# Score products of an attention layer moved from 96-row weights to 64x64 tiles of the array

**Profile.** How to read it: one execution, slowest core, us unless ns; L and a number is a source line. 1 busy time by engine, 2 the same in 40 slices (tenths; PEclk the granted TensorE clock), 3 DMA queues, 4 the chain that set the end, 5 groups by cost and what they waited for, 6 DMA issues and landing times. The chain is left out here.

```text
span 594.3 us, 17801 instructions
## 1 busy us (share of the span) xinstructions
PE 495.9 (83%) x5793; PEld 368.5 (62%) x5793; DVE 499.3 (84%) x1239; ACT 405.4 (68%) x878; POOL 347.1 (58%) x360
## 2 busy tenths in 40 slices
PE   2238688999889989999999899999989989889972
PEld 1114466676667667767766667666667767667751
DVE  5857458898789999999999999999999989888753
ACT  3324566776568778777777787777887787666752
POOL 8455343665555666666666666666666666542353
PEclk9999789998789999999999999999999999889985
DMA  2176665454565565566656666665565566553000
GB/s 64 45 180 140 143 145 127 106 122 112 127 153 125 136 146 124 138 136 135 139 141 148 151 151 151 140 146 137 128 131 137 136 135 139 129 126 87 27 19 18
DMA packets 115597, 73.12 MB, mean 123 GB/s; under 512 B 9440, under 2 KB 108256, under 8 KB 115552
## 3 DMA queue, kind: packets, MB, share of 16 engines
q1 hardware_dynamic: 115552, 72.55, 53.0%
HBM read 34.24 MB, written 29.36 MB: 107 GB/s over the span
## 5 line engine op out<-in xcount | busy, mean ns | idle before, releaser
L602 ACT ACTIVATE probs<-ps_t 128x512 f32<-128x512 f32 x320 | 183.1, 594 | 68.0 <-PE ps_t L407 65.2
L841 DVE TENSOR_REDUCE nmax<-ps_s 128x2 f32<-128x512 f32 x256 | 171.8, 681 | 45.9 <-PE ps_s L394 43.1
L382 PE MATMUL ps_s<-k_st,q_st 96*128 96x512 bf16 x256 | 101.5, 397 | 53.1 <-DMA k_st<-scratch 53.0
L399 PE MATMUL ps_t<-q_st,k_st 100*128 100x128 bf16 (+3 forms) x1024 | 128.2, 238 | 0.5 <-DMA q_st<-nmax_t 0.5
L399 PEld LDWEIGHTS ps_t<-q_st,k_st 100*128 100x128 bf16 x1024 | 106.4, 116 | 34.0 <-issue 4.1
L394 PE MATMUL ps_s<-mask_s,ident_b 128*128 128x256 bf16 (+1 forms) x384 | 123.1, 321 | 0.0
L838 DVE TENSOR_REDUCE nmax<-ps_s 128x4 f32<-128x512 f32 x128 | 87.4, 683 | 5.6 <-PE ps_s L394 4.5
L407 PE MATMUL ps_t<-mask_t,ident_b 128*128 128x128 bf16 (+2 forms) x576 | 83.2, 217 | 0.0
L441 PE MATMUL ps_v<-probs,v_st 128*32 128x256 f32 (+3 forms) x2048 | 82.8, 302 | 0.0
L977 POOL TENSOR_TENSOR rot<-qk_b,sin_t 128x512 f32<-128x512 f32 x32 | 41.5, 1296 | 69.7 <-DMA qk_b<-qk_a 69.7
L441 PEld LDWEIGHTS ps_v<-probs,v_st 128*32 128x32 f32 x2048 | 57.3, 109 | 35.0 <-issue 17.5
(11 more groups left out here) (94 smaller groups left out, 934.9 us busy)
## 6 DMA issues: line engine op xcount, KB each, us to landing
scratch<-parts SPq DMA_DIRECT2D x64, 384.0 KB, 5.2
q_st<-scratch SPq DMA_DIRECT2D x64, 192.0 KB
k_st<-scratch SPq DMA_DIRECT2D x64, 192.0 KB
qk_b<-qk_a SPq DMA_DIRECT2D x64, 128.0 KB, 4.1
x_in<-in_L_attn_x SPq DMA_DIRECT2D x32, 128.0 KB, 4.5
x_res<-in_L_attn_x SPq DMA_DIRECT2D x32, 128.0 KB, 4.3
out<-y_out SPq DMA_DIRECT2D x32, 128.0 KB, 3.3
q_st<-nmax_t SPq DMA_DIRECT2D x128, 4.0 KB, 1.8
```

The lines of the kernel that those rows point to most:

```text
L382: nc.tensor.matmul(bank[:, :], q_st[0:SROWS, n.r, p, 128:256], k_st[0:SROWS, n.r, p, :, :, :].rearrange("p s j b -> p (s j b)"), start=Tru ...
L399: nc.tensor.matmul(bank[:, col:col + N - KB * blk], k_st[0:TROWS, n.r, p, :, :, blk].rearrange("p s j -> p (s j)"), q_st[0:TROWS, n.r, p, ...
L602: nc.scalar.activation(probs[:, k, :], ps_t[(10 * n.c + k) % len(ps_t)][:, :], ACT.Exp, scale=1.0 / math.sqrt(DH)).then_inc(probs_ready, 1)
L841: nc.vector.tensor_reduce(cols[:, p + k % 3, :, 1], bank.rearrange("q (s k) -> q s k", s=2), AX.X, ALU.max, negate=True).then_inc(s_used, 1)
```

**Timings so far.**

- time, median of three: 591.21 us
- the profiled execution: 594.3 us span
- TensorE matmuls: 495.9 us busy, 83%, 5793 instructions
- VectorE: 499.3 us, 84%, 1239
- ScalarE: 405.4 us, 68%, 878
- GpSimd: 347.1 us, 58%, 360
- max reductions of the scores (L841, L838): 171.8 and 87.4 us
- exponentials (L602): 183.1 us
- DMA: 73.12 MB in 115597 packets, mean 123 GB/s

**Reference program.**

```python
qkv = (x @ w_qkv).reshape(b, n, 3, 16, 8)          # b = 32, n = 256
q, k = rotate(q, cos, sin), rotate(k, cos, sin)
scores = einsum('bhqd,bhkd->bhqk', q, k) / sqrt(8)
attn = softmax(where(causal, scores, -inf))
x = layernorm(x + (attn @ v) @ w_o)
xd, wd = mx_quantize(x), mx_quantize(w_ffn)        # blocks of 32
out = layernorm(x + xd @ wd.T + bias)
```

**Change tried.** A head's 48 stack rows (50 with the two rows of maxima) now lie in one half of the partitions, the other head of the pair in the other half, and every score product is a 64x64 tile: `tile_position` (64 s, 64 c) has head s of the pair in its rows and pair c of two, four pairs apart, in its columns. Both directions have 10 units of 512 columns per element, and one loop (`units`) issues unit k of both, with the two directions in opposite row halves and both column halves one after the other. The keys keep their natural order. The maxima are reduced in 10 units, four of them in two instructions. SBUF keeps six planes of parts (before 12), and six DMAs write them to the scratch, some of them reading one plane two or three times. ScalarE's three casts that made the copies are gone. The stacks have four buffers in place of three, the maxima come in eight DMAs in place of four, the loop over slots is unrolled, and a small matmul spreads the scales at the start. The weights are permuted for the new order of rows.

```diff
-U = 3
+R = 3
+W = 4
...
-S_UNITS = 12
-X_COLS = ((0, 0), (1, 256), (3, 448))
+UNITS = 10
+PLANES = ((0, 3, 1, 0), (7, 12, 2, 3), (3, 5, 1, 1), (8, 11, 2, 4), (5, 6, 1, 2), (6, 7, 1, 5))
...
+def unit_of(k):
+
+    return (0, 0) if k < 2 else (1 + (k - 2) // 2 % 2, (k - 2) // 4)
+
+
+def score_pieces(k):
+
+    kind, g = unit_of(k)
+    if kind == 0:
+        return [(a, 1, 128 * a, 128) for a in range(4)]
+    if kind == 1:
+        return [(2 * g + j, 3, 256 * j, 256) for j in range(2)]
+    return [piece for j in range(2) for piece in ((2 * g + j, 2, 256 * j, 192), (2 * g + j, 0, 256 * j + 192, 64))]
+
+
+def turned_pieces(k):
+
+    kind, g = unit_of(k)
+    if kind == 0:
+        return [(a, 2, 128 * a, 128) for a in range(4)]
+    if kind == 1:
+        return [(2 * g + j, 0, 256 * j, 256) for j in range(2)]
+    return [piece for j in range(2) for piece in ((2 * g + j, 1, 256 * j + 64, 192), (2 * g + j, 3, 256 * j, 64))]
...
-        parts = sb("parts", [128, U, 2 * TERMS, N], BF16)
-        q_st = sb("q_st", [128, U, PAIRS, N], BF16)
-        k_st = sb("k_st", [128, U, PAIRS, 2, KB, NKB], BF16)
-        v_st = sb("v_st", [128, U, NKB, PAIRS, 32])
-        nmax = sb("nmax", [128, U, 2 * PAIRS * TILES])
-        nmax_p = sb("nmax_p", [128, 2, 2 * PAIRS * TILES], BF16)
-        nmax_t = sb("nmax_t", [64, U, 128], BF16)
-        probs = sb("probs", [128, 10, 512])
+        parts = sb("parts", [128, R, 6, N], BF16)
+        q_st = sb("q_st", [128, W, PAIRS, N], BF16)
+        k_st = sb("k_st", [128, W, PAIRS, N], BF16)
+        v_st = sb("v_st", [128, R, NKB, PAIRS, 32])
+        nmax = sb("nmax", [128, R, PAIRS * NKB])
+        nmax_p = sb("nmax_p", [128, 2, PAIRS * NKB], BF16)
+        nmax_t = sb("nmax_t", [64, R, 128], BF16)
+        probs_a = sb("probs_a", [128, R, 2, 512])
+        probs_x = sb("probs_x", [128, UNITS - 2, 512])
...
                 n = b + 3
                 if n.here:
-                    if n.after(U):
-                        sp.wait_ge(s_stk[n.r], split_old)
-                    sp.wait_ge(copies1, copied_value)
-                    sp.wait_ge(copies2, split_value)
-                    sp.wait_ge(part3, split_value)
-                    for half in range(2):
-                        rows = slice(64 * half, 64 * half + 64)
-                        sp.dma_start(scratch[n.r, :, rows, :].rearrange("t p n -> p t n"),
-                                     parts[rows, n.r, :, :]).then_inc(s_scr[n.r], 16)
+                    if n.after(R):
+                        sp.wait_ge(s_stk[n.r], n.turn(64, 0))
+                    sp.wait_ge(part2, n.count(1, 1))
+                    sp.wait_ge(part3, n.count(1, 1))
+                    for first, last, step, of in PLANES:
+                        sp.dma_start(scratch[n.r, first:last:step, :, :
+                                             ].rearrange("t p n -> p t n"),
+                                     parts[:, n.r, of:of + 1, :].broadcast_to([128, len(range(first, last, step)), N])
+                                     ).then_inc(s_scr[n.r], 16)
                 n = b + 1
                 if n.here:
-                    sp.wait_ge(max_ready, max_value)
-                    for k in range(4):
-                        row = q_st[SROWS + k:SROWS + k + 1, n.r, :, :].rearrange("p a (t n) -> p (a t) n", t=TILES)
-                        sp.dma_start(row, nmax_t[16 * k:16 * k + 16, n.r, :]).then_inc(s_mrow[n.r], 16)
+                    sp.wait_ge(max_ready, n.count(1, 1))
+                    for part in range(2):
+                        for s in range(2):
+                            p, first = 64 * s + SROWS + part, 32 * part + 16 * s
+                            for c in range(2):
+                                sp.dma_start(q_st[p:p + 1, n.w, 4 * c:4 * c + 4, :].rearrange("p a (b q) -> p (a b) q", b=NKB),
+                                             nmax_t[first:first + 16, n.r, KB * c:KB * c + KB]
+                                             ).then_inc(s_mrow[n.r], 16)
                 n = b + 3
                 if n.here:
-                    sp.wait_ge(s_scr[n.r], written)
-                    if n.after(U):
-                        sp.wait_ge(t_made, t_old)
+                    sp.wait_ge(s_scr[n.r], n.turn(16 * len(PLANES), 16 * len(PLANES)))
+                    if n.after(W):
+                        sp.wait_ge(t_made, n.count(UNITS, UNITS - UNITS * W))
...
-            s_units = []
-            for p in range(0, PAIRS, 2):
-                s_units += [(1, p), (1, p + 1), (0, p)]
-
-            def score_unit(n, k):
-
-                tile, p = s_units[k]
-                bank = ps_s[k % len(ps_s)]
-                if n.after(1) or k >= len(ps_s):
-                    pe.wait_ge(s_used, n.count(S_UNITS, k + 1 - len(ps_s)))
-                if k == 0:
-                    pe.wait_ge(consts_ready, 1)
-                    if n.fixed and n.c == 0:
-                        nc.tensor.transpose(ps_o[:, 0:128], xd[:, 0, :], ident).then_inc(wf_turned, 1)
-                    arrived(pe, s_stk, n, 4)
-                if tile == 1:
-                    nc.tensor.matmul(bank[:, :], q_st[0:SROWS, n.r, p, 128:256],
-                                     k_st[0:SROWS, n.r, p, :, :, :].rearrange("p s j b -> p (s j b)"),
-                                     start=True, stop=True)
-                    o = bank[:, :].rearrange("q (k b) -> q k b", b=NKB)[:, :, 2:4]
-                    m = mask_s[:, :, :, :].rearrange("q s j b -> q (s j) b")
+            def eye(s):
+
+                return ident_b[64 * s:64 * s + 64, 64 * s:64 * s + 64]
+
+            def score_piece(n, k, i, c):
+
+                s, bank = k % 2, ps_s[(UNITS * n.c + k) % len(ps_s)]
+                a, b, col, w = score_pieces(k)[i]
+                rows = slice(64 * s, 64 * s + SROWS)
+                nc.tensor.matmul(bank[64 * c:64 * c + 64, col:col + w], q_st[rows, n.w, 4 * c + a, KB * b:KB * b + KB],
+                                 k_st[rows, n.w, 4 * c + a, 0:w], start=(i == 0), stop=True,
+                                 tile_position=(64 * s, 64 * c), skip_group_check=True)
+
+            def score_mask(n, k, c):
+
+                s, bank, kind = k % 2, ps_s[(UNITS * n.c + k) % len(ps_s)], unit_of(k)[0]
+                o, m = bank[64 * c:64 * c + 64, :], mask_s[64 * s:64 * s + 64, :]
+                if kind == 0:
+                    o, m = o.rearrange("q (a k) -> q a k", a=4)[:, :, KB:2 * KB], m.unsqueeze(1).broadcast_to([64, 4, KB])
+                elif kind == 1:
+                    o, m = o.rearrange("q (a k) -> q a k", a=2)[:, :, 3 * KB:], m.unsqueeze(1).broadcast_to([64, 2, KB])
                 else:
-                    for j in range(2):
-                        nc.tensor.matmul(bank[:, 256 * j:256 * j + 256], q_st[0:SROWS, n.r, p + j, 0:128],
-                                         k_st[0:SROWS, n.r, p + j, :, :, 0:2].rearrange("p s j b -> p (s j) b"),
-                                         start=(j == 0), stop=True, skip_group_check=True)
-                    o = bank[:, :].rearrange("q (a k) -> q a k", a=2)
-                    m = mask_s[:, :, :, :].rearrange("q s j b -> q (s j b)").unsqueeze(1).broadcast_to([128, 2, 256])
-                nc.tensor.matmul(o, ident_b[:, :], m, start=False, stop=True, skip_group_check=True).then_inc(s_made, 1)
-
-            def t_block(n, bank, col, p, blk):
-
-
-                nc.tensor.matmul(bank[:, col:col + N - KB * blk],
-                                 k_st[0:TROWS, n.r, p, :, :, blk].rearrange("p s j -> p (s j)"),
-                                 q_st[0:TROWS, n.r, p, KB * blk:N], start=(col == 0), stop=True,
-                                 skip_group_check=True)
-
-            def t_mask(bank, first, blocks, step):
-
-                o = bank[:, first:first + blocks * step].rearrange("p (i c) -> p i c", c=step)[:, :, 0:KB]
-                return nc.tensor.matmul(o, ident_b[:, :], mask_t[:, :].unsqueeze(1).broadcast_to([128, blocks, KB]),
-                                        start=False, stop=True, skip_group_check=True)
-
-            def t_unit(n, k):
-
-                bank = ps_t[(10 * n.c + k) % len(ps_t)]
-                if n.after(1) or k >= len(ps_t):
-                    pe.wait_ge(probs_ready, n.count(10, k + 1 - len(ps_t)))
-                if k == 0:
-                    arrived(pe, s_mrow, n, 4)
-                if k % 5 == 0:
-                    for j in range(4):
-                        t_block(n, bank, 128 * j, 4 * (k // 5) + j, 2)
-                    t_mask(bank, 0, 4, 128).then_inc(t_made, 1)
+                    o = o.rearrange("q (a b k) -> q a b k", a=2, k=KB)[:, :, 2:4, :]
+                    m = m.unsqueeze(1).unsqueeze(1).broadcast_to([64, 2, 2, KB])
+                return nc.tensor.matmul(o, eye(s), m, start=False, stop=True, tile_position=(64 * s, 64 * c),
+                                        skip_group_check=True)
+
+            def turned_piece(n, k, i, c):
+
```

(178 more changed lines are left out.)

210 lines of the change are left out of this document (82 added, 128 removed).

**Forecast.** VectorE was taken to set the pace at 14.9 us per element with small waits. Some 27 steady elements times 1.5 us give 40 us, the start perhaps 3: 591 - 43 = 548 us, range 528 to 573.

**After the run.** New time over old: 1.2025, so slower.

The changed kernel takes 709.88 us (median of four, 707.25 to 715.7), the kernel before 589.48 us in the same comparison: ratio 1.2025, interval 1.1957 to 1.2093. It is a fifth slower, where 548 us were forecast. Single executions of one kernel can come out a few per cent slow, so every ratio leaves such executions out, and the two numbers in brackets behind a ratio are its 95% interval. The profiled execution took 710.58 us with a span of 708.8.

The account below looks back on a forecast made before the run.

Parts of the forecast that it names:

- the fourth stack buffer should remove most of the 1.5 us wait: TensorE's wait for the stacks from the scratch, 1.5 us per element, would mostly go with a fourth stack buffer.
- the 14.9 us that were forecast for the whole element: Steady time per element: VectorE at about 14.7 us sets the pace, 14.9 with small waits.
- Less work for TensorE on the scores: TensorE's 168 small products and masks per element: 3 us if tiles overlap perfectly, 6.7 at 0.04 us each; 7.6 before.
- The reductions: VectorE's maxima per element: six of 0.68 us and four pairs of 0.82 us, 7.4 us instead of 8.2.
- VectorE as the fullest engine: VectorE at about 14.7 us per element sets the pace; TensorE needs at most about 14 us.
- The way to the other side: 64-row tiles on TensorE not overlapping, 0.08 us per product: 20.5 us per element, about 700 us; slower at all: 0.06.

**Why the prediction was wrong.**

- **The main cause.** An element now takes 20.5 us in place of 16.1, because one circle of waits between TensorE and the in-order DMA queue of SyncE got longer. In it TensorE works from its first unit that needs the next stacks to the transposing of the row maxima; SyncE's queue then issues the DMAs of the maxima and behind them the four reads of the next stacks, which TensorE waits for. Two pieces grew in the round that was followed. The maxima go in eight DMAs in place of four: 6.03 us of issuing against 3.38. And TensorE now has more work, at a lower clock, between that unit and the transposing: 6.08 us against 1.84. Against this stands a wait of 2.5 us in the queue that went away. With the maxima in four DMAs and nothing else changed, the kernel took 610.09 us and not 709.88; with the stack reads issued ahead of the maxima alone 623.28; with both 568.26, 3.1% under the kernel before. So fewer issues and the reads ahead of the maxima take back 142 us, more than the 120 that were lost, and the rest of the change, taken together, is a gain. In the two kernels with four DMAs the maxima stand beside other query columns, so they show times only.

- **The failed step: "the fourth stack buffer should remove most of the 1.5 us wait".** The wait of TensorE for the stacks was read as one for a free buffer, and for the kernel before that holds: its queue stood 30.1 us in 12 waits, just ahead of the stack reads, for the products that free a buffer. With four buffers that wait is gone from the queue. But the wait of TensorE grew from 1.5 to 6.3 us per element (88.2 us in 14 waits), since the reads still stand behind the maxima, and the maxima now come later and take longer to issue. The forecast priced TensorE, VectorE and ScalarE and put the queue of SyncE at nothing: it issues some 16 us of DMAs per element after the change (3.4 to 4.3 for the writes, 6.0 for the maxima, 3.3 for the stacks, 3.0 for the rest), more than the 14.9 us that were forecast for the whole element. The memory traffic was not at fault: the DMA share fell from 0.63 to 0.46. The Trainium skill says in "DMA: Bandwidth & Descriptors", "Anatomy of one DMA — SWDGE (gpsimd) path", that a semaphore wait of a DMA is done by the sequencer that issues it, before dispatch. The queue here is SyncE's, and its trace agrees: the first stack read was issued at 400.64 us, 0.10 us behind the last of the maxima, though the writes to the scratch had been issued by 390.77.

- **Not every DMA more is a loss.** Cutting the six writes to the scratch to two, 2 to 3 us fewer of issuing, left the time at 709.28 us, because the queue only waited longer for the maxima, 6.6 us in place of 4.8. And cutting the four DMAs of the maxima of the old kernel into eight cost that kernel 603.91 - 588.78 = 15 us, not 100, because its queue had 2.5 us of waiting behind them.

- **A term that was missing: the clock.** The forecast counted products at the pace of a busy TensorE. After 6.47 us of idleness the granted clock, as a fraction of 2.4 GHz, was 0.56 in the next 6 us, close to the level of 1.2 GHz, and this piece of work leads to the maxima. With 24 products per element that nobody needs put into the wait, the clock was 1.00 there, the piece took 3.74 us in place of 6.08, and the kernel 654.15 us: 2.1 us of each round came from the lower clock. A shorter wait helped as well: in one round with four DMAs of maxima TensorE idled for 3.10 us, and the piece took 3.74 us at a clock of 1.00. The Trainium skill, "TensorE: Matmul & The Clock Gate", "Part 1: The HAM clock gate", says "the default state is throttled, and activity releases the throttle"; the 0.56 after the idle stretch and the 1.00 after a busy one agree.

- **What was right.** Less work for TensorE on the scores: the ten pairs of units, one of each direction, took some 4.9 us in one slot, the first two of them 0.8 us each at the lower clock and the others 0.4 to 0.5, inside the 3 to 6.7 us that were forecast, against 7.6 before. The reductions: 0.549 + 0.278 us for a split pair, 0.82 forecast. VectorE as the fullest engine: with four DMAs and the reads first it was busy 91% of the time at 15.5 us per element, 14.9 forecast, and this kernel took 568.26 us. That lies inside the forecast range of 528 to 573, but it is another kernel than the one that was forecast. The way to the other side that the forecast named, tiles that do not overlap at 0.08 us per product, is not what happened; that its 700 us came near the measured time is chance.

- **What stays open.** The stack reads ahead of the maxima gave 87 us where 33 were expected. The wait for the landing of the scratch writes was 1.4 us and not 2.9 us per element, which explains 40 us of the missing 54; how the rest divides between shorter issues and the clock was not tried. No run put the first unit back to its old place behind the value product, which would take some 2 us of work at full clock (3.74 - 1.84) out of the circle, and none took the 64x64 tiles alone without the new DMAs. What the 15 us of the old kernel with eight DMAs consist of was not followed.

**What to carry to other kernels.**

List the issues of a DMA queue with their lengths like those of an engine, and follow each wait in it to what stands behind: a DMA that waits for a late result holds back every prefetch that is queued after it. Issue prefetches ahead of late, short transfers, and when a layout change splits a transfer, ask where the extra issues fall. When a busy engine is made faster, look for a circle through the queues, since the freed time may come back as idleness and a lower clock.

**What the runs showed of the hardware that was not expected.**

Halving what a small DMA carries did not shorten its issue: the median issue was 589 ns for sixteen rows of 128 bytes and 589 ns for sixteen of 256 bytes. The issue of a 192 KB stack read held the queue for 0.75 to 0.83 us. Products that nobody needs, put into a wait of TensorE, made the kernel 55.7 us faster.

The lines of the two kernels with eight and with four DMAs of maxima, by tile, where the duration is the shortest, median and longest issue in ns:

```profile
L303 SPq DMA_DIRECT2D q_st<-nmax_t x80: 524/589/1609, 251.3 to 439.9; - x80
```

```profile
L302 SPq DMA_DIRECT2D q_st<-nmax_t x48: 566/589/1643, 252.8 to 440.0; - x48
```
